# Last layer norm of a two-layer transformer block: first tile's rows made by ScalarE, order of the MLP products changed, epsilon put into the aggregation

## What was changed

Three things are changed. Epsilon: the statistics buffer has room for a third triple, whose last element is filled once with 128 x epsilon, so that `bn_aggr` returns the variance plus epsilon, and VectorE's addition (`guard_variance`) goes away for n = 1 to 3. First tile of the last layer norm: VectorE negates the mean, ScalarE writes x3 - mean to `xc3` and then `xc3` x rstd to `xm`, and VectorE, not ScalarE, evacuates the transposed rows. Order on TensorE: the first tile's transpose comes before the second half of `down_low`, and the first tile's down products, two before and two after the second tile's up products, now come three before the second tile's transpose and one after it.

```diff
--- before.py
+++ after.py
@@ -90,9 +90,9 @@
         var0 = sb("var0", [P, TILES])
         dg = sb("dg", [P, TILES, P])
 
-        bst = sb("bst", [P, 4, TILES, 6])
+        bst = sb("bst", [P, 4, TILES, 9])
         mv = sb("mv", [P, 4, TILES, 2])
-        veps = sb("veps", [P, 4, TILES])
+        veps0 = sb("veps0", [P, TILES])
         rstd = sb("rstd", [P, 4, TILES])
         neg_half = sb("neg_half", [P, TILES])
         x1, x2, x4 = (sb(f"x{i}", [P, TILES, D]) for i in (1, 2, 4))
@@ -137,6 +137,8 @@
         w_up = sb("w_up", [P, NC, P])
         w_dn = sb("w_dn", [P, NC, D])
         xm = sb("xm", [P, TILES, D])
+        neg_mean3 = sb("neg_mean3", [P, 1])
+        xc3 = sb("xc3", [P, D])
         xm_t = sb("xm_t", [P, TILES, P])
         gt = sb("gt", [P, TILES, NC, P])
         rw = sb("rw", [P, 1])
@@ -151,8 +153,8 @@
         r_mean, r_xc, r_var, r_qu, r_q, r_dg, x1_copied, x2_copied, x3_copied = (
             sem(f"r_{n}") for n in ("mean", "xc", "var", "qu", "q", "dg", "x1_copied", "x2_copied", "x3_copied"))
 
-        raw_st, stats, veps_ok, rstd_ok = ([sem(f"{n}{i}") for i in range(4)]
-                                           for n in ("raw_st", "stats", "veps_ok", "rstd_ok"))
+        raw_st, stats, rstd_ok = ([sem(f"{n}{i}") for i in range(4)] for n in ("raw_st", "stats", "rstd_ok"))
+        zero_bst, eps_ok, veps0_ok = (sem(n) for n in ("zero_bst", "eps_ok", "veps0_ok"))
         x_ok = [sem(f"x_ok{i}") for i in range(5)]
 
         w_sum, w_tot, w_mean, w_scale, w_round, w_clip, w_int, w_ok1, w_ok2 = (
@@ -175,8 +177,8 @@
         f_dn8, f_dnb, f_dn7, f_dnrows, f_dn, f_wdn = (
             sem(f"f_{n}") for n in ("dn8", "dnb", "dn7", "dnrows", "dn", "wdn"))
 
-        m_xn, m_tr, m_h, m_g, m_y, m_out = (sem(f"m_{n}") for n in ("xn", "tr", "h", "g", "y", "out"))
-        m_xt = [sem(f"m_xt{t}") for t in range(TILES)]
+        m_nm, m_xc, m_tr, m_h, m_g, m_y, m_out = (sem(f"m_{n}") for n in ("nm", "xc", "tr", "h", "g", "y", "out"))
+        m_xt, m_xn = ([sem(f"m_{n}{t}") for t in range(TILES)] for n in ("xt", "xn"))
 
         mask4 = field["mask4"]
         x_tok = field["x_tok"].rearrange("p (t d) -> p t d", t=TILES)
@@ -303,11 +305,13 @@
                 one = slice(t, t + 1)
                 if n == 0:
                     gp.wait_ge(r_var, t + 1)
-                    nc.gpsimd.tensor_scalar(veps[:, 0, one], var0[:, one], EPS, None, ALU.add).then_inc(veps_ok[0], 1)
+                    nc.gpsimd.tensor_scalar(veps0[:, one], var0[:, one], EPS, None, ALU.add).then_inc(veps0_ok, 1)
+                    gp.wait_ge(veps0_ok, t + 1)
+                else:
+                    gp.wait_ge(stats[n], t + 1)
+                guarded = mv[:, n, t, 1:2] if n else veps0[:, one]
                 gp.wait_ge(half_ok, 1)
-                gp.wait_ge(veps_ok[n], t + 1)
-                nc.gpsimd.tensor_tensor(rstd[:, n, one], veps[:, n, one], neg_half[:, one], ALU.pow
-                                        ).then_inc(rstd_ok[n], 1)
+                nc.gpsimd.tensor_tensor(rstd[:, n, one], guarded, neg_half[:, one], ALU.pow).then_inc(rstd_ok[n], 1)
 
             def clip_w2():
 
@@ -560,10 +564,13 @@
                 nc.scalar.activation(dn_rows[:], dn_mix.rearrange("p (c o) -> p c o", c=NC), ACT.Copy
                                      ).then_inc(f_dnrows, 1)
 
-            def evacuate_xm0():
-
-                act.wait_ge(m_tr, 1)
-                nc.scalar.activation(xm_t[:, 0], xm_turned[0][:, 0:P], ACT.Copy).then_inc(m_xt[0], 1)
+            def normalise3_0():
+
+                act.wait_ge(m_nm, 1)
+                nc.scalar.activation(xc3[:], x3[0][:, 0:D], ACT.Identity, bias=neg_mean3[:]).then_inc(m_xc, 1)
+                act.wait_ge(m_xc, 1)
+                act.wait_ge(rstd_ok[3], 1)
+                nc.scalar.activation(xm[:, 0], xc3[:], ACT.Copy, scale=rstd[:, 3, 0:1]).then_inc(m_xn[0], 1)
 
             def evacuate_wdn():
 
@@ -631,9 +638,9 @@
             evacuate_pt(1, 0)
 
             load_table(ACT.Gelu)
+            normalise3_0()
             evacuate_wup()
             evacuate_wdn()
-            evacuate_xm0()
             gelu_up(0)
             gelu_up(1)
 
@@ -641,6 +648,9 @@
         def _(dve):
             nc.vector.memset(warm[:], 0.0).then_inc(warm_ok, 1)
             nc.vector.memset(scratch[:], 0.0).then_inc(scratch_ok, 1)
+            nc.vector.memset(bst[:], 0.0).then_inc(zero_bst, 1)
+            dve.wait_ge(zero_bst, 1)
+            nc.vector.memset(bst[:, :, :, 8:9], D * EPS).then_inc(eps_ok, 1)
 
             def rotate_k0():
 
@@ -680,17 +690,13 @@
             def raw_statistics(n, t):
 
                 dve.wait_ge(x_ok[n], t + 1)
-                nc.vector.bn_stats(bst[:, n, t], source(n, t)).then_inc(raw_st[n], 1)
+                dve.wait_ge(eps_ok, 1)
+                nc.vector.bn_stats(bst[:, n, t, 0:6], source(n, t)).then_inc(raw_st[n], 1)
 
             def statistics(n, t):
 
                 dve.wait_ge(raw_st[n], t + 1)
                 nc.vector.bn_aggr(mv[:, n, t], bst[:, n, t]).then_inc(stats[n], 1)
-
-            def guard_variance(n, t):
-
-                dve.wait_ge(stats[n], t + 1)
-                nc.vector.tensor_scalar(veps[:, n, t:t + 1], mv[:, n, t, 1:2], EPS, None, ALU.add).then_inc(veps_ok[n], 1)
 
             def weight_mean(i):
 
@@ -791,11 +797,16 @@
                 nc.vector.tensor_scalar(xn[:, t], x2_sum[t], mv[:, 2, t, 0:1], rstd[:, 2, t:t + 1], ALU.subtract,
                                         ALU.mult).then_inc(a_xn, 1)
 
-            def normalise3(t):
-
-                dve.wait_ge(rstd_ok[3], t + 1)
-                nc.vector.tensor_scalar(xm[:, t], x3[t][:, 0:D], mv[:, 3, t, 0:1], rstd[:, 3, t:t + 1], ALU.subtract,
-                                        ALU.mult).then_inc(m_xn, 1)
+            def negate_mean3():
+
+                dve.wait_ge(stats[3], 1)
+                nc.vector.tensor_scalar(neg_mean3[:], mv[:, 3, 0, 0:1], -1.0, None, ALU.mult).then_inc(m_nm, 1)
+
+            def normalise3():
+
+                dve.wait_ge(rstd_ok[3], 2)
+                nc.vector.tensor_scalar(xm[:, 1], x3[1][:, 0:D], mv[:, 3, 1, 0:1], rstd[:, 3, 1:2], ALU.subtract,
+                                        ALU.mult).then_inc(m_xn[1], 1)
 
             def subtract_max(t, u):
 
@@ -825,10 +836,10 @@
                 dve.wait_ge(a_rd, t + 1)
                 nc.vector.tensor_tensor(ont[:, t], num_den[t][1], rden[:, t], ALU.mult).then_inc(a_ot, 1)
 
-            def evacuate_xm1():
-
-                dve.wait_ge(m_tr, 2)
-                nc.vector.tensor_copy(xm_t[:, 1], xm_turned[1][:, 0:P]).then_inc(m_xt[1], 1)
+            def evacuate_xm(t):
+
+                dve.wait_ge(m_tr, t + 1)
+                nc.vector.tensor_copy(xm_t[:, t], xm_turned[t][:, 0:P]).then_inc(m_xt[t], 1)
 
             def keep_x2(t):
 
@@ -838,7 +849,7 @@
 
             def keep_x3(t):
 
-                dve.wait_ge(m_xn, t + 1)
+                dve.wait_ge(m_xn[t], 1)
                 nc.vector.tensor_tensor(x3b[:, t], x3[t][:, 0:D], bias[:, 1], ALU.add).then_inc(x3_copied, 1)
 
             def add_out(t):
@@ -861,7 +872,6 @@
             scale_w(0)
             centre_x(0)
             weight_mean(1)
-            guard_variance(1, 0)
             scale_w(1)
             apply_state(1, 1)
             measure_x(0)
@@ -871,7 +881,6 @@
             raw_statistics(1, 1)
             statistics(1, 1)
             centre_x(1)
-            guard_variance(1, 1)
             measure_x(1)
             step_x(1)
             quantise_x(1)
@@ -887,13 +896,11 @@
             add_ternary(0)
             raw_statistics(2, 0)
             statistics(2, 0)
-            guard_variance(2, 0)
             round_g1()
             normalise2(0)
             add_ternary(1)
             raw_statistics(2, 1)
             statistics(2, 1)
-            guard_variance(2, 1)
             keep_x2(0)
             keep_x2(1)
             normalise2(1)
@@ -906,16 +913,15 @@
             evacuate_pt(1, 1)
             raw_statistics(3, 0)
             statistics(3, 0)
-            guard_variance(3, 0)
+            negate_mean3()
             invert_weights(1)
             divide_values(1)
-            normalise3(0)
+            evacuate_xm(0)
             keep_x3(0)
             raw_statistics(3, 1)
             statistics(3, 1)
-            guard_variance(3, 1)
-            normalise3(1)
-            evacuate_xm1()
+            normalise3()
+            evacuate_xm(1)
             keep_x3(1)
             add_out(0)
             add_out(1)
@@ -1142,7 +1148,7 @@
 
             def transpose_xm(t):
 
-                pe.wait_ge(m_xn, t + 1)
+                pe.wait_ge(m_xn[t], 1)
                 if t == 0:
                     pe.wait_ge(a_pt[2], 2)
                 else:
@@ -1225,14 +1231,14 @@
             down_low(0)
             values(1)
             transpose_up()
+            transpose_xm(0)
             down_low(1)
             project_o(1)
-            transpose_xm(0)
```

(4 more changed lines are left out.)

## The computation

```python
def _layernorm(x, axis=-1, eps=1e-05):
    m = jnp.mean(x, axis=axis, keepdims=True)
    v = jnp.var(x, axis=axis, keepdims=True)
    return (x - m) / jnp.sqrt(v + eps)
...
# _L1_ffn_ref
h = jnp.einsum('bsd,dh->bsh', x, W_exp) + b_exp
h = butterfly(h, up_weights, D_HIDDEN)
h = jax.nn.gelu(h + up_bias, approximate=False)
h = butterfly(h, down_weights, D_HIDDEN)
y = jnp.einsum('bsh,hd->bsd', h, W_con) + b_con
return y + down_bias
...
x = x + _L0_xattn_ref(_layernorm(x, axis=-1), ctx_1024, ctx_1024)
x = x + _L0_ffn_ref(_layernorm(x, axis=-1), L0_ffn_w1, L0_ffn_w2)
x = x + _L1_xattn_ref(_layernorm(x, axis=-1), ctx_1024, ctx_1024, ...)
x = x + _L1_ffn_ref(_layernorm(x, axis=-1), ...)
```

## The kernel as it stood

| | |
|---|---|
| time, median of 2 runs | 45.02 us (44.08 and 45.97) |
| profiled execution, its own time | 44.25 us |
| its span, slowest core (all cores) | 42.5 us (41.5 to 42.5) |
| granted TensorE clock, by core | 0.996 to 1.000 |
| TensorE matmul busy | 37.8 us (89% of the span) |
| VectorE busy | 29.4 us (69%) |
| ScalarE busy | 28.2 us (66%) |
| GpSimd busy | 28.8 us (68%) |
| share of the chain that ended last | TensorE 71%, VectorE 16% |

### Profiler output for the unedited kernel

How to read it: one execution, slowest core, us unless ns; L and a number is a source line. 1 busy time by engine, 2 the same in 40 slices (tenths; PEclk the granted TensorE clock), 3 DMA queues, 4 the chain that set the end, 5 groups by cost and what they waited for, 6 DMA issues and landing times.

```text
span 42.5 us, 1014 instructions; the slowest of 8 cores (41.5 to 42.5 us)
## 1 busy us (share of the span) xinstructions
PE 37.8 (89%) x333; PEld 26.4 (62%) x333; DVE 29.4 (69%) x85; ACT 28.2 (66%) x69; POOL 28.8 (68%) x50
## 2 busy tenths in 40 slices
PE   0999999999999998978999999998999996799800
PEld 0331784469878674645997357547978975589600
DVE  0001999699579899999779699999679886340310
ACT  2910695396099978988999946969659384739100
POOL 4970997989970998899983999999999501300000
PEclk9999999999999999999999999999999999999999
DMA  0168476998998950000000000000000000000022
GB/s 0 8 222 265 56 158 224 293 267 249 398 275 319 367 218 23 0 0 0 23 0 0 0 8 8 0 0 0 15 0 0 0 0 0 0 0 0 0 66 58
DMA packets 1883, 3.74 MB, mean 88 GB/s; under 512 B 211, under 2 KB 982, under 8 KB 1878
## 3 DMA queue, kind: packets, MB, share of 16 engines
q1 hardware_dynamic: 1878, 3.69, 28.5%
HBM read 3.55 MB, written 0.13 MB: 87 GB/s over the span
## 4 chain that ended last, share of the span: by engine, by line
PE 71%; DVE 16%; issue 3%; POOLq 1%; POOL 1%; ACT 1%; DVEq 0%
PE psum L928 11%; PE psum L950 9%; PE psum L935 9%; PE psum L1054 5%; PE psum L1039 4%; PE psum L1169 4%; PE psum L1067 3%; PE psum L943 3%; PE psum L1108 3%; PE psum L1161 3%; PE psum L1119 2%; DVE rden L820 2%; DVE bst L683 2%; PE psum L1000 2%; PE psum L1009 2%
## 5 line engine op out<-in xcount | busy, mean ns | idle before, releaser
L309 POOL TENSOR_TENSOR rstd<-veps,neg_half 128x1 f32<-128x1 f32 x8 | 4.5, 557 | 3.6 <-DVE veps L693 3.3
L928 PE MATMUL psum<-warm 128*128 128x512 bf16 (+1 forms) x13 | 5.0, 544 | 1.0 <-DVE warm L642 1.0
L950 PEld LDWEIGHTS psum<-pr,dg 128*128 128x128 f32 x32 | 4.0, 191 | 1.1 <-issue 1.0
L486 ACT ACT_TABLE_LOAD x3 | 3.8, 1283 | 0.8 <-PEq L1334 0.8
L935 PE MATMUL psum<-kv,prefix 128*128 128x512 f32 x8 | 4.1, 639 | 0.0
L950 PE MATMUL psum<-pr,dg 128*128 128x128 f32 x32 | 4.1, 278 | 0.0
L928 PEld LDWEIGHTS psum<-warm 128*128 128x128 bf16 x13 | 1.7, 141 | 2.8 <-issue 1.7
L583 ACT ACTIVATE gt<-psum,b_up 128x128 f32<-128x128 f32 x8 | 2.3, 369 | 1.6 <-PE psum L1161 1.6
L672 DVE TENSOR_TENSOR pr<-psum,q 128x512 f32<-128x512 f32 x4 | 2.8, 692 | 0.6 <-PE psum L935 0.6
L328 POOL TENSOR_TENSOR gup<-tree_pack_s,gup 128x32 f32<-128x32 f32 (+4 forms) x5 | 2.9, 573 | 0.4
L343 POOL TENSOR_TENSOR gdn<-tree_pack_s,gdn 128x32 f32<-128x32 f32 (+4 forms) x5 | 2.7, 548 | 0.3
(11 more groups left out here) (138 smaller groups left out, 100.1 us busy)
## 6 DMA issues: line engine op xcount, KB each, us to landing
tree_pack_s<-all_dram SPq DMA_DIRECT2D x1, 1016.0 KB, 9.7
w_pack_s<-all_dram SPq DMA_DIRECT2D x2, 256.0 KB, 6.4
diag_pack_s<-all_dram SPq DMA_DIRECT2D x1, 512.0 KB, 10.4
up_pack_s<-all_dram SPq DMA_DIRECT2D x1, 268.0 KB, 9.9
dn_pack_s<-all_dram SPq DMA_DIRECT2D x1, 260.0 KB, 6.6
k_pack_s<-all_dram SPq DMA_DIRECT2D x1, 256.0 KB, 3.2
ctx_pack_s<-all_dram SPq DMA_DIRECT2D x1, 196.0 KB, 7.2
attn_pack_s<-all_dram SPq DMA_DIRECT2D x1, 193.0 KB, 7.8
```

Of the source, the lines that this page charges most:

```text
L309: nc.gpsimd.tensor_tensor(rstd[:, n, one], veps[:, n, one], neg_half[:, one], ALU.pow).then_inc(rstd_ok[n], 1)
L486: nc.scalar.activation(scratch[:, 1:2], scratch[:, 0:1], function)
L928: nc.tensor.matmul(bank[b][:, 0:columns], warm[:].broadcast_to([P, P]), warm[:].broadcast_to([P, columns]), start=True, stop=True)
L950: last = nc.tensor.matmul(retained[t][:, 0:D], dg[:, t], pr0[:, t, d], start=False, stop=(d == HD - 1))
```

## Timing with the edit

Run time went down by 0.64%.

| | before | after |
|---|---|---|
| time, median | 44.19 us (43.74 to 45.97, 31 runs) | 43.82 us (43.55 to 45.12, 32 runs) |
| ratio to before | | 0.9936, 95% interval 0.9914 to 0.9959 |
| span of the profiled execution, all cores | 41.5 to 42.5 us | 41.3 to 42.3 us |
| granted TensorE clock, by core | 0.996 to 1.000 | 1.000 |
| chain that ended last | TensorE 71%, VectorE 16% | TensorE 70%, VectorE 12%, ScalarE 9% |

The change made the kernel faster by 0.64%, 0.28 us of 44.19; the interval is 0.18 to 0.38 us. That is about half of what was forecast. The ratio compares only executions no more than 1.5% slower than the fastest of their kernel (before, those up to 44.37 us), while the medians in the table hold all of them and lie 0.37 us apart.

The account below looks back on a forecast made before the run. The second tile's chain, with TensorE in program order, was taken to set the end. Gains 0.2 + 0.4 + 0.05 less 0.1 made 0.55 us, from 44.1 to 43.5 us, 8 times in 10 between 42.9 and 44.5.

Parts of the forecast that it names:

- moved down products: End of kernel, TensorE: the first tile's four down passes, 0.45 us, leave the end; 0.4 counted because Gelu sets the pace.
- hold of the second transpose: Before the second tile's transpose: the last of three first-tile down products placed ahead may hold it up by 0.05 us.
- delay of the output projection: Second tile's output projection: the first tile's transpose put ahead costs about 0.12 us and delays it by up to 0.06.
- ScalarE's rows: First tile, last layer norm: two ScalarE steps of about 0.3 us give its rows at 34.0, making room for moved passes.
- Epsilon addition: Second tile's chain at the end: the variance guard goes, 0.17 us and a handover, about 0.2 us gained.
- end of the first tile's Gelus: First tile, ScalarE: Gelu ends near 36.9 instead of 37.57, so three down products fit before the second transpose.
- Second layer norm: Second layer norm, VectorE: the same guard goes, but VectorE then waits for scores anyway; 0.05 us counted.
- rival that ScalarE comes late: ScalarE's steps late behind its table load; second tile's output projection held 1 us, end 44.6; slower by over 2%: 0.07.

## Afterwards

### Why the prediction had the direction right and the size wrong

The forecast was a gain of about 0.55 us, from 44.1 to 43.5. The median went from 44.19 to 43.82 us; by the ratio of 0.9936 the gain is 0.28 us (0.18 to 0.38). The range of 42.9 to 44.5 held the time, but it would also have held an unchanged 44.19; the size of the gain was off by a factor of two. By distances inside the traces the gain is 0.39 us, and the 0.16 missing there is one term: the moved down products were forecast at 0.4 us and gave 0.23. The other terms come to 0.16 (0.22 + 0.07 - 0.13), forecast 0.15 (0.2 + 0.05 - 0.1), partly by luck: the hold of the second transpose cost 0.12 instead of 0.05, and the gains beside it were each 0.02 larger and the delay of the output projection 0.04 smaller than forecast.

**Main cause of the gain.** Most of it is the removal of VectorE's epsilon addition. The kernel before with this alone changed took 0.24 us less from its last reciprocal to its last sum (6.84 instead of 7.08 us) and 0.07 less in the softmax stretch ahead of it (8.64 instead of 8.71), together 0.31 us of the whole change's 0.39 by the same distances (0.32 + 0.07). ScalarE's rows and the new order together add 0.08. The times alone would not show this: the kernel with the epsilon alone changed had a ratio of 0.9895 (0.9848 to 0.9943) to the kernel before, the whole change 0.9936 (0.9914 to 0.9959).

**Epsilon addition (the guard of the variance) on the second tile's chain: forecast 0.2, right.** The second tile's normalised rows began 3.15 us after the last reciprocal instead of 3.37.

**Moved down products: forecast 0.4, measured 0.23.** This is the step that failed most. The forecast was that the first tile's four down passes, 0.45 us, would leave the end of the kernel almost in full. The prediction saw that Gelu would set the pace and named its start, 0.59 us after the second tile's up products, and its length, 1.14 us, but charged only 0.05 us for it and did not carry the sum to the end. In the changed kernel the up products begin at 37.67, Gelu runs from 38.26 to 39.40, and the last sum starts at 39.98: from the last Gelu's end to the sum there are a handover to TensorE, two passes and the drain behind them, 0.58 together (a handover took 0.14 from the end of the first tile's first Gelu piece, 36.13, to its down products, 36.27). 0.59 + 1.14 + 0.58 = 2.31 us from the up products to the sum; the kernel before took 2.53 (37.75 to 40.28). The difference, 0.22, is all that could be gained by taking passes out. So the last Gelu, and no longer the row of passes, set the end. With the changed kernel made to read the first tile's activations, which lay ready, so that the last down products waited for no Gelu (its second tile's result then leaves its own activations out), the end came 0.21 us sooner (2.44 us instead of 2.65 from the evacuation of the transpose to the sum), and the four passes then gave 0.44 of the forecast's 0.45.

**Hold of the second transpose: forecast 0.05, measured 0.12.** The third down product of the first tile needs that tile's third Gelu, and TensorE does not pass it by: the transpose began 0.65 us after VectorE began the rows, 0.47 before. With two products ahead of the transpose and two behind it, the evacuation came 0.83 us after the rows began instead of 0.95, and the last sum 6.63 us after the last reciprocal instead of 6.76. The end of the first tile's Gelus was forecast rightly, near 36.9 (35.76 + 1.14), but the estimate did not ask which single piece the transpose then stood behind: the third piece ended at 36.64, its product's two passes began at 36.79 and 36.91, and the rows had been done at 36.78. The Trainium skill, "PSUM — Partial Sum Buffer", section "Engine vs sequencer instructions", says that matrix products start and complete in program order; this trace agrees, with a transpose whose input was done at 36.78 starting at 37.02 behind the products listed ahead of it.

**ScalarE's rows: forecast to make room and cost up to 0.06, about right.** ScalarE's two steps ran at 33.30 and 33.68 for 0.35 and 0.40 us, the first tile's up products began 0.66 us sooner (1.76 instead of 2.42 us after the reciprocal), and the statistics behind the second tile's output projection began 0.02 later. By itself this gives nothing: a kernel with these rows but the down products in their old order took 6.86 us from reciprocal to sum, the one without ScalarE's rows 6.84. The down products that moved into the room gave 0.10 net (0.23 less 0.12 to 0.13). Whether they could have moved without it was not run. An estimate from the kernel before: its first tile's last Gelu ended at 37.57, a handover of 0.14 and two passes of 0.11 later it is 37.93, and the second tile's up products began at 37.75, so they would have been held up by 0.18 us of the 0.23.

**Second layer norm: forecast 0.05, measured 0.07.** VectorE's rows for the second tile come earlier there (done at 24.26, with the scores running from 23.85), and their transpose then waits for TensorE's scores, to 24.44, instead.

**The rival that ScalarE comes late** and holds the projection back by 1 us happened only in small: the first tile's rows were done at 34.08 and TensorE took them at 34.14, 0.60 us after it began the transposes ahead of them, where before the next products followed these by 0.49. So TensorE waited 0.1 us for ScalarE's rows, and the statistics behind the projection lost 0.02 by it and the transpose together.

What stays open: the distances add up to 0.39 us, the medians of all executions lie 0.37 apart, and the ratio says 0.28 with an upper bound of 0.38. No row was found that gives 0.1 back: from VectorE's first work on the loaded k to its last sum the least delayed core took 35.79 us before and 35.41 after. The measured time is that of the slowest core, and cores of one execution differ by up to 0.6 us before their first statistics, in both kernels. In the four kernels run as experiments the ratios gave 0.15 to 0.27 us more than the distances (0.47 against 0.31 with the epsilon alone), so times and distances disagree by that much in either direction. That this spread is the whole difference was not shown.

### What to carry to other kernels

Before passes are moved out of the end of a kernel, add up the other engine's chain to the same last instruction, with its handover and the drain behind it: the gain is the smaller of the passes' time and the slack between the two chains, here 0.22 of 0.45 us. In an in-order queue, work that fills a gap must be ready before the critical instruction behind it: two products fitted ahead of the transpose at no cost, the third cost 0.12 us, though it would have fitted just behind. And test the parts of a change one at a time; here the smallest edit, a tiny instruction taken off the chain, carried 0.31 us of 0.39.

### What the runs showed of the hardware

The aggregation takes a third triple at almost no cost: `bn_aggr` over nine elements took 0.20 us and over six 0.18, against 0.17 us and a handover for the separate addition on one element. Taken off the chain, that addition was worth 0.22 to 0.24 us.

```profile
35.52 0.20 DVE L699 BATCH_NORM_AGGREGATE mv<-bst 128x2 f32<-128x9 f32 x1
```

Against it, the row of before for the same tile:

```profile
35.47 0.18 DVE L688 BATCH_NORM_AGGREGATE mv<-bst 128x2 f32<-128x6 f32 x1
```
